# Pairing the halves: one VectorE op for both halves of the head pairs in a gated delta-rule scan

## What was changed

The product, the sum and the outer product of a step become one op on 128 x 512 for both halves, with a semaphore `both` of their own. The two ops whose scalar operand differs from half to half, for u and for the state, stay one op for each half. An op that reads what both of these wrote waits for both semaphores `links`.

```diff
+            both = sem3("both")
...
+                flat4 = [P, S2, dh, dh]
+
                 def step(t):
-                    k = [pairs_k[:, s, t, :].unsqueeze(1).to_broadcast(flat3) for s in range(S2)]
+                    k = pairs_k[:, :, t, :].unsqueeze(2).to_broadcast(flat4)
                     for s in range(S2):
                         if t:
-                            dve.wait_ge(links[s], 5 * t)
-                        dve.tensor_tensor(prod[:, s], state[:, s], k[s], ALU.mult).then_inc(links[s], 1)
+                            dve.wait_ge(links[s], 2 * t)
+                    dve.tensor_tensor(prod[:, :, :, :], state[:, :, :, :], k, ALU.mult).then_inc(both, 1)
+                    dve.wait_ge(both, 3 * t + 1)
+                    dve.tensor_reduce(a_k[:, :, :], prod[:, :, :, :], AX.X, ALU.add).then_inc(both, 1)
+                    dve.wait_ge(both, 3 * t + 2)
                     for s in range(S2):
-                        dve.wait_ge(links[s], 5 * t + 1)
-                        dve.tensor_reduce(a_k[:, s], prod[:, s], AX.X, ALU.add).then_inc(links[s], 1)
-                    for s in range(S2):
-                        dve.wait_ge(links[s], 5 * t + 2)
                         dve.scalar_tensor_tensor(out=pairs_u[:, s, t, :], in0=a_k[:, s], scalar=pairs_g[:, s, 0, t].unsqueeze(1),
                                                  in1=pairs_u[:, s, t, :], op0=ALU.mult, op1=ALU.subtract).then_inc(links[s], 1)
                     for s in range(S2):
-                        dve.wait_ge(links[s], 5 * t + 3)
-                        dve.tensor_tensor(outp[:, s], pairs_u[:, s, t, :].unsqueeze(2).to_broadcast(flat3), k[s], ALU.mult).then_inc(links[s], 1)
+                        dve.wait_ge(links[s], 2 * t + 1)
+                    dve.tensor_tensor(outp[:, :, :, :], pairs_u[:, :, t, :].unsqueeze(3).to_broadcast(flat4), k, ALU.mult).then_inc(both, 1)
+                    dve.wait_ge(both, 3 * t + 3)
                     for s in range(S2):
-                        dve.wait_ge(links[s], 5 * t + 4)
                         dve.scalar_tensor_tensor(out=state[:, s], in0=state[:, s], scalar=pairs_g[:, s, 1, t].unsqueeze(1),
                                                  in1=outp[:, s], op0=ALU.mult, op1=ALU.subtract).then_inc(links[s], 1)
...
                 for s in range(S2):
-                    dve.wait_ge(links[s], 5 * P)
+                    dve.wait_ge(links[s], 2 * P)
```

## The computation

```python
def _gdn(x, Wq, Wk, Wv, Wb, Wg, Wo, bo):          # B=4..16 sequences, S tokens, H=16 heads of Dh=16
    ...
    S0 = jnp.zeros((B, H, Dh, Dh), x.dtype)
    def step(Sst, inp):
        q_t, k_t, v_t, b_t, g_t = inp
        Sst = Sst * g_t[..., None, None]
        kS = jnp.einsum('bhk,bhkv->bhv', k_t, Sst)
        Sst = Sst + b_t[..., None, None] * jnp.einsum('bhk,bhv->bhkv', k_t, v_t - kS)
        o_t = jnp.einsum('bhk,bhkv->bhv', q_t, Sst)
        return (Sst, o_t)
    _, out = jax.lax.scan(step, S0, (qt, kt, vt, bt, gt))
    ...
```

## Where the time went without the edit

| | before |
|---|---|
| time, median of 3 (lowest to highest) | 3243.76 us (3242.21 to 3244.52) |
| the profiled execution | 3234.88 us, span 3232.8 us |
| VectorE busy, share of the span | 1831.9 us, 57% |
| first and last start of a product of the scan (L2057) | 1415.9 us, 1838.1 us |

### Its profile

One profiled execution on the slowest core, in us unless ns is written; L12 is line 12 of the kernel. 1 busy time (PEld: TensorE's weight loads), 2 busy tenths in 40 slices (PEclk: granted clock), 3 DMA queues, 4 the chain that ended last, 5 costly groups with the idle time before them and its releaser, 6 DMA issues. The chain is left out here.

```text
span 3232.8 us, 46406 instructions
## 1 busy us (share of the span) xinstructions
PE 2394.2 (74%) x15308; PEld 1758.1 (54%) x15309; DVE 1831.9 (57%) x4330; ACT 925.8 (29%) x2174; POOL 486.3 (15%) x437
## 2 busy tenths in 40 slices
PE   4972882899994996546666187966768866799996
PEld 2752441788883564235555174644446654577764
DVE  4872443455553111479999836889957755222225
ACT  2750220455541111132222021111138731122221
POOL 5534003121122001100000012000010004300015
PEclk9995996899995998865555577978879967899999
DMA  5003112433227001010000001000026655221224
GB/s 174 2 26 113 54 55 76 152 95 90 79 79 243 26 28 35 19 62 10 10 10 4 12 4 57 1 0 0 0 95 236 235 199 196 96 63 62 63 72 123
DMA packets 225566, 238.79 MB, mean 74 GB/s; under 512 B 18684, under 2 KB 203261, under 8 KB 223357
## 3 DMA queue, kind: packets, MB, share of 16 engines
q1 hardware_dynamic: 213890, 205.26, 19.5%
q0 software_dynamic: 11520, 31.47, 3.1%
HBM read 132.25 MB, written 102.33 MB: 73 GB/s over the span
## 5 line engine op out<-in xcount | busy, mean ns | idle before, releaser
L1275 PE MATMUL f_up_ps<-f_up_w,f_xT 128*128 (+1 forms) x1228 | 462.6, 515 | 1.6 <-ACT f_xT L1181 1.6
L1291 PE MATMUL f_y_ps<-f_down_w,f_hT 128*128 (+3 forms) x1190 | 295.1, 388 | 15.9 <-DVE f_hT L1434 15.9
L1432 DVE TENSOR_SCALAR f_hT<-f_hT_ps 128x256 f32<-128x256 f32 (+1 forms) x196 | 93.2, 486 | 374.2 <-PE f_hT_ps L1281 374.2
L1275 PEld LDWEIGHTS f_up_ps<-f_up_w,f_xT 128*128 128x128 f32 x1228 | 222.8, 194 | 138.8 <-issue 69.0
L1291 PEld LDWEIGHTS f_y_ps<-f_down_w,f_hT 128*128 128x128 f32 (+1 forms) x1190 | 213.4, 191 | 50.2 <-DVE f_hT L1434 12.8
L1162 POOL DMA_INDIRECT f_yg<-slot_outputs,f_slot x112 | 107.6, 961 | 823.0 <-DMA slot_outputs<-f_y 767.6
L1749 PE MATMUL dn_scores<-dn_qT,dn_kT 32*128 32x128 f32 x512 | 121.2, 407 | 139.2 <-DVE dn_upper L1788 80.2
L1423 DVE TENSOR_TENSOR f_hid<-f_gate,f_up_ps 128x352 f32<-128x352 f32 x111 | 57.6, 519 | 243.4 <-ACT f_gate L1195 243.2
L1749 PEld LDWEIGHTS dn_scores<-dn_qT,dn_kT 32*128 32x128 f32 x512 | 103.9, 297 | 157.5 <-DVE dn_upper L1788 74.5
L778 DVE SCALAR_TENSOR_TENSOR a_prob<-a_ring,a_e 128x512 f32<-128x512 f32 x128 | 80.9, 684 | 182.5 <-PE a_ring L570 142.6
L1780 ACT ACTIVATE dn_decay<-dn_decays,dn_neg_G 128x128 f32<-128x128 f32 x256 | 73.2, 368 | 315.5 <-PE dn_decays L1759 315.5
(11 more groups left out here) (360 smaller groups left out, 5082.0 us busy)
## 6 DMA issues: line engine op xcount, KB each, us to landing
a_e<-a_skew SPq DMA_DIRECT2D x32, 1024.0 KB, 5.8
a_skew<-a_g SPq DMA_DIRECT2D x16, 2048.0 KB, 7.6
f_xTr<-slot_rows SPq DMA_DIRECT2D x141, 128.0 KB, 2.0
slot_outputs<-f_y SPq DMA_DIRECT2D x141, 128.0 KB, 1.7
a_skew<-a_g SPq DMA_DIRECT2D x16, 1024.0 KB, 4.7
f_up_w<-in_f_w SPq DMA_DIRECT2D x18, 704.0 KB, 11.2
slot_rows<-zeros SPq DMA_DIRECT2D x1, 10112.0 KB, 28.8
f_up_w<-in_f_w SPq DMA_DIRECT2D x8, 1024.0 KB, 14.3
```

What stands on the lines that cost most here:

```text
L1275: mm = pe.matmul(out, xT[:, c, :], up_w[:, e, c, lo:hi], start=c == 0 and not biased, stop=c == DC - 1)
L1291: mm = pe.matmul(psY[:, 0:D], hT[0:m, j, :], down_w[0:m, e, j, :], start=j == 0 and not biased, stop=j == NI - 1)
L1432: i_ = dve.tensor_scalar(hT[:, lo:hi, :], psH[:, c, 0:hi - lo, :], 1.0, None, ALU.mult)
```

## Expected

VectorE alone was taken to bound the scan: 0.62 us more a step times 128 is 79 us, less 10 us, +69 us, or about +57 us with cheap double waits. Forecast 3308 us, between the two sums, range 3284 to 3328 us.

## Timing with the edit

New time over old: 1.0153, so slower.

| | before | after |
|---|---|---|
| time, median of 4 (lowest to highest) | 3243.28 us (3242.21 to 3244.52) | 3288.66 us (3286.68 to 3295.12) |
| ratio, with 95% interval | | 1.0153 (1.0135 to 1.0171) |
| the profiled execution | 3234.88 us, span 3232.8 us | 3288.88 us, span 3287.1 us |
| scan, first product's start to the last state update's end | 425.0 us | 489.0 us |
| stage behind, from there to its last VectorE add | 104.3 us | 95.6 us |

The kernel became slower. In the profiled executions the scan grew by 64.0 us, the stage behind it shrank by 8.7 us, the rest moved by 1.0 us: 54.3 us between the two profiled spans.

A forecast was written before the change was run, and what follows sets the result against it.

The forecast's parts named there:

- VectorE bounds the scan: In the scan, VectorE has no idle gap; a step takes 3.08 us and all 128 lie on the path.
- a pair of narrow ops costs less than its extent: In the scan before, a pair of 256-wide ops extends over 0.77 us but costs 0.67, the next starting 0.10 us early.
- a dependent op starts only behind the end: In the changed scan, every op needs the whole result before it, so its full extent counts, then a hand-over.
- hand-overs of 0.04 us (one semaphore) and 0.10 us (two): Between dependent VectorE ops after the change: 0.04 us where one semaphore is awaited, 0.10 us where two are.
- 0.70 us for a wide op: In the changed scan, a 512-wide VectorE op takes 0.70 us, 0.74 with its hand-over.
- 0.39 and 0.89 us for the pairs for u and the state: In a changed step, the u pair extends over 0.39 us and the state pair 0.89, each plus a 0.10 us hand-over.
- forecast at 3.70 us: One changed scan step: product, sum and outer product 0.74 us each, u 0.39 + 0.10, state 0.89 + 0.10.
- the prediction's main sum: Scan growth: 0.62 us a step times 128 is 79 us, less 10 us from score quarters, so +69 us.
- Its other sum: Growth if the double wait in the scan costs no more than a single one: about +57 us.
- a score quarter fills the 0.20 us behind the state pair: Behind 52 scan steps, an independent score quarter fills the state's end and hand-over, giving 10 us back.
- The strongest way to the other side: In the scan, dependent ops start 0.10 us early: step 2.88 us, kernel about 3218 us; chance of faster 0.04.
- nothing else on the path moves: Outside the scan, the path keeps its length, 0 us; TensorE and ScalarE work in the scan's shadow.

## Looking back

### Why the prediction was right on the scan and too high on the total

The main cause of the slowdown: in the scan every op needs the result of the one before, and before the change the two halves of the pairs, taken in turn, hid each other's latency on VectorE: the next pair of ops started 0.10 us ahead of the end of the pair in front. One op for both halves exposes that latency: the next op now starts 0.03 to 0.04 us behind the end, or 0.10 to 0.11 us behind it where it waits for two semaphores. The cost was taken apart on the chip. With the old narrow ops, but each pair waiting for both halves of the pair before it, the scan took 498.5 us in place of 425.0: 73.5 us for the lost overlap alone. Merging the product, the sum and the outer product on top of that, with one semaphore everywhere, gave back 25.3 us (473.2 us). The second semaphore that is awaited at two of the five hand-overs of a step in the changed kernel cost 15.8 us (489.0 us). Together 73.5 - 25.3 + 15.8 = 64.0 us, the growth of the scan.

- The prediction's step that VectorE bounds the scan and that all of a step lies on the path was right: a step grew from 3.08 to 3.64 us, and the scan of 128 steps by 64.0 us.
- That a pair of narrow ops costs less than its extent, because the next op starts before its end, and that a dependent op starts only behind the end, was right: in the profile after, the sum starts 0.72 us after the product's start, while the product behind a 512-wide score quarter (one of 52 ops that VectorE does for the stage behind, on which the scan does not depend) starts 0.60 us after the quarter's start. One-element memsets put into all five hand-overs of a step left the scan at 488.0 us, so this time stands empty.
- The hand-overs of 0.04 us (one semaphore) and 0.10 us (two) came out at 0.03 to 0.04 and 0.10 to 0.11 us, and with one semaphore everywhere all were 0.03 to 0.04 us. The row from which 0.10 us was taken did not show a second semaphore alone, and that its figure held was in part luck. In the kernel before, the second semaphore of the op that starts at 1858.42 us was TensorE's, and its matmuls ended at 1857.23 + 1.13 = 1858.36 us, 0.04 us behind the VectorE op in front. Cleaner are the same ops at 1874.99 us: there TensorE was done at 1875.29 us, 0.13 us ahead of the VectorE op's end, and the hand-over took 0.11 us:

```profile
1857.23 1.13 PE L2200 MATMUL dn_o<-dn_wo,dn_aT 128*128 128x256 f32 x4
...
1874.16 1.13 PE L2200 MATMUL dn_o<-dn_wo,dn_aT 128*128 128x256 f32 x4 [1.50 <-ACT dn_aT L2139]
...
1874.99 0.43 DVE L2156 TENSOR_TENSOR x<-x,dn_bo 128x256 f32<-128x256 f32 x1
1875.53 0.42 DVE L2169 TENSOR_TENSOR x<-x,dn_o 128x256 f32<-128x256 f32 x1
```

- The extents were sized a little high: 0.70 us for a wide op measured 0.69, 0.39 and 0.89 us for the pairs for u and the state measured 0.38 and 0.88. A step was forecast at 3.70 us and took 3.64. So the scan grew by 64.0 us and not by the 69 us that the prediction's main sum gave. Its other sum, 57 us if a double wait costs no more than a single one, fell with its condition: a double wait did cost more.
- That a score quarter fills the 0.20 us behind the state pair in 52 steps was right: the quarter starts 0.79 us after the state pair's start and the next product 0.60 us after that, where a step without a quarter has 0.98 us from the state pair to the product.
- The strongest way to the other side, a dependent op starting 0.10 us before its predecessor's end and the kernel ending near 3218 us, did not happen: in the changed kernel no op that depends on the one in front starts less than 0.03 us behind its end.
- The step that failed is "nothing else on the path moves". The stage behind the scan took 95.6 us in place of 104.3 us in the profiled executions, with the same 824 matmuls, at a mean granted TensorE clock of 0.83 in place of 0.75; eight score matmuls took 1.15 us at 2.4 GHz and 2.07 us at 1.2 GHz. Inside the stage the clock fell from 2.4 to 1.2 GHz once in the changed kernel and twice in the kernel before. This is not a gift of the merged ops: across six kernels with the same TensorE work in this stage it took 95.5 to 114.4 us, at clocks from 0.83 to 0.67, with and without merged ops: 95.5 to 95.8 us with one fall, 104.3 with two, 113.5 to 114.4 with three. What decides how often the clock falls is not shown.

The total was forecast at 3308 us and came to 3288.66 us, so of a forecast growth of about 64 us 45 were seen between the medians (44 to 56 by the interval of the ratio). The forecast had no term for the stage behind, so which way that stage moved was luck: with three falls of the clock there, as in the kernel with one semaphore, the same scan would have ended about 18 us later (an estimate, 113.5 - 95.6). The profiled executions account for 54.3 us: 64.0 for the scan, less 8.7 in the stage behind, less 1.0 elsewhere. Nearly all of the remaining 9 us lie in the kernel before, whose profiled execution took 3234.88 us against a median of 3243.28 us. Seven later executions of it hint at the clock again: the three above 3244 us had a mean granted clock of 0.827 to 0.828 over the whole program, the four below 3242 us one of 0.829 to 0.830, and the profiled one 0.831. The timed executions keep no record of their stages, so in which stage those 9 us are is not shown.

The Trainium skill, VectorE: DVE Perf Modes, section "Rules for kernel authors", says of chained VectorE ops to minimise the number of ops, not of semaphores. This case differs: with three ops fewer a step the scan became 64.0 us longer, and taking out the second semaphores alone made it 15.8 us shorter. The number of ops counts as that rule has it only where the waits are alike (25.3 us saved). The Trainium skill, VectorE: DVE Perf Modes, section "The TRN2 errata — SBUF-src ops pay a fixed extra latency per instruction", gives (N + 151) / 0.96 ns for a float32 `tensor_tensor` add, 691 ns at N = 512. The trace agrees: the wide products here, the same kind of op with a multiplication, took a median of 692 ns.

### What to carry to other kernels

In a chain of dependent VectorE ops, look at how far the next op starts ahead of the end of the one before: two independent halves in turn saved about 0.13 us at each of the five hand-overs of a step here (0.10 us ahead of the end in place of 0.03 to 0.04 us behind it), 73.5 us in all, more than the 25.3 us that merging saved. Where ops must be merged, let the writers of one result count on one semaphore, since a hand-over with a second wait took 0.10 to 0.11 us in place of 0.03 to 0.04. Before some microseconds saved in one stage are believed, look at TensorE's granted clock in the next: when one semaphore had saved 15.8 us in the scan, the stage behind took 17.9 us longer at a lower clock, and the kernel gained nothing.

### What the runs showed of the hardware

- The stage behind the scan, with the same 824 matmuls, took from 95.5 us at a mean granted clock of 0.83 to 114.4 us at 0.67; busy TensorE grew from 78.3 to 96.7 us, which is 18.4 of those 18.9 us. TensorE had been idle for 62 to 75 us ahead of it in all six kernels, and the granted clock was 0.50 there.
- A 128x1 memset issued behind a 128x512 product started 0.64 us after the product's start, before the end of the product at 0.69 us, and delayed the op that waited for that product by nothing.
- Waiting for two semaphores that the same engine had raised put 0.10 to 0.11 us between two VectorE ops, waiting for one 0.03 to 0.04 us.
